# Transformer block on 8 cores: part 1 of the head pairs' transposes and its copy moved, longer fillers in the first norm

## Chip, cores, metric

One Trainium2 chip; the same program runs on its 8 cores, each on two of the 16 sequences, with nothing exchanged between them. The metric is the device time in microseconds of the slowest core. The page and the trace of a run are those of one profiled execution, taken on the slowest of its cores (here core 5).

## What is computed

A block of three layers on x, 16 sequences of 512 tokens and 128 features, all in fp32: half a mixture of experts, attention, half the same mixture again.

```python
x = x + 0.5 * ffn(layernorm(x))     # 32 experts of 64 hidden units, 8 taken per token, one shared expert
x = x + attention(layernorm(x))     # causal, 16 heads of 64, rotary embedding on q and k
x = x + 0.5 * ffn(layernorm(x))
# attention: out = softmax(mask(q k^T / 8)) v, then out @ W_out
```

## The kernel before

Each core holds its two sequences transposed (features on partitions) and goes through three stages, each engine with its own in-order instruction stream and semaphores between them. The order of the work is written out by hand in every stream.

**First norm.** Lines 1068 to 1077 of TensorE's stream: `center_mm(0)` subtracts the mean by a matmul, ScalarE squares and copies it, `var_mm(0)` sums the squares with eight one-column matmuls, VectorE and GpSimd make rstd, `rstd_mm(0)` spreads it by transposes, VectorE scales, `logits_mm(0)` and the first gate follow. Between them stand `keep_warm` (L700): matmuls of x_tile(0) into a bank that the gate overwrites, whose result nobody reads, of `KEEP_COLS` columns (L120: 256, 256, 256).

**First mixture layer.** Gate, up and down matmuls for the two sequences, with the weights streamed in at the start. Later steps begin the attention of head pair 0.

**Attention, head pairs 0 to 15** (two heads each, eight pairs a sequence). `head_pair(m)` in each stream. TensorE: the q projection of pair m+2 into qk_ps, one chunk of values into misc_ps (pairs 0 to 11; late, behind the k projection, in pairs 3, 4, 8 and 11), the transpose of the inverse row sums (`inverse_t`, L954), part 0 of the transposes of pair m's exponentials, score groups 0 and 1 of pair m+1 (L919), the k projection (L643 to 645), part 1 of the transposes (L945), score group 2, part 2, and `attend` (L967), which accumulates weights times values into misc_ps. In pairs 4, 8 and 12 (burst pairs) `inverse_t` comes right behind the q projection, and the output projection of the last four pairs (`out_burst`, L980) follows it.

A part of the transposes fills both banks weights_or_transposed and out_or_transposed (512 columns each in parts 0 and 1, 256 in part 2), and the next part waits until both are copied to e_cols. `ON_ACT` deals out the copies: part 0 and part 2 both to ScalarE (L1210), part 1 one to ScalarE and one to VectorE (L1688); in pairs 13 and 14 all are ScalarE's.

VectorE in pair m: the result of pair m-1 (`take_o`, L1702), the reciprocal of the row sums (L1692), the q projection (L1667 a product with the cosines, L1668 a shuffle), the inverse's copy (L1697), the maxima of score groups 0 and 1 of pair m+1 (L1679, one instruction and a short reading per block of rows), its copy of part 1, the k projection, the maxima of group 2. ScalarE: the values' copy (L1214), part 0, exponentials of group 0 (L1200), part 1, exponentials of group 1, part 2, exponentials of group 2. GpSimd rotates q and k (L1362, L1366).

**Work spread among the pairs.** Norm 3 (second sequence, for attention): centering matmul in pair 1, `var_mm` in pair 2 (`to_spare_bank`), rstd in pair 3. Norm 4 (first sequence, for the last layer): pairs 9, 10 and 11. Logits of the last layer's first sequence: pair 11, and its routing in small lots on VectorE in pairs 11 to 15. misc_ps is taken by values, centering, rstd, `out_burst` and attend in turn; variances 3 and 4 and the logits use columns from 128 of weights_or_transposed, so part 1 of pairs 2, 10 and 11 waits until VectorE has read them (L933 to L936).

**Last mixture layer.** As the first, then the output.

SP's queue issues the DMAs: weights at the start, and in the pairs the spread of the inverses (two per pair) and the return of saved weights.

Of the kernel before, what the change touches and what calls it, by code (L numbers as in the profile page):

```python
# [18 lines left out]
P = 128  # L19
# [97 lines left out]
W_T_AT = ((0, FIRST_WEIGHTED[0] - 1), (1, LAG), (3, 3))  # L117

WARM_COLS = (384, 384, 128)
KEEP_COLS = (256, 256, 256)  # L120

START_AT = (28, 30, 32, 34)
VALUES_AT = (30, 32, 34, 36)
# [146 lines left out]
def program(nc, dram, out_dram):  # L270
    with ExitStack() as ctx:
# [128 lines left out]
        def wbc_bank(k):  # L400
# [24 lines left out]
        o_ps = misc_ps  # L425
        norm_ps = (misc_ps, misc_ps, misc_ps, misc_ps, misc_ps, misc_ps)
        var_ps_at = [qk_ps[:, 0:SUB], misc_ps[:, 0:SUB], qk_ps[:, 0:SUB],
                     wbc_ps[:, P:P + SUB], wbc_ps[:, P:P + SUB], qk_ps[:, 0:SUB]]
        route_ps = (misc_ps, misc_ps, wbc_ps[:, P:2 * P], misc_ps)

        def w_t_ps(r):
            return (qk_ps if r == 2 else misc_ps)[0:SPLIT * E, :].bitcast(BF16)
# [4 lines left out]
        def x_tile(s):  # L437
            return x[:, s * T:(s + 1) * T]
# [84 lines left out]
        def on_act(m, part):  # L523

            return (0, 1) if m in ROUTED_IN else ON_ACT[part]

        def taken(m, part):

            return PARTS_OF_PAIR * m + part + 1
# [10 lines left out]
        with nc.Block() as block:  # L540
# [99 lines left out]
            def _(pe):  # L640
# [25 lines left out]
                def var_mm(n):  # L666

                    pe.wait_ge(squared, n + 1)
                    if n == 1:
                        pe.wait_ge(centered, n + 1)  # L670
                        pe.wait_ge(w_t_up, 1)
                        pe.wait_ge(rows_up, 1)
                    if n == 5:
                        pe.wait_ge(rows_up, 3)
                    if n in (3, 4):
                        pe.wait_ge(part_taken[0], taken(2 if n == 3 else 10, 0))
                    for j in range(SUB):
                        last = nc.tensor.matmul(var_ps_at[n][:, j:j + 1], sq[:, j * P:(j + 1) * P], mean_col[:],
                                                start=True, stop=True)
                    last.then_inc(var_ps, 1)  # L680
# [16 lines left out]
                    for cols in WARM_COLS:  # L697
                        nc.tensor.matmul(gate_ps[0][:, 0:cols], causal[:, 0:P], causal[:, 0:cols], start=True, stop=True)

                def keep_warm(cols):  # L700

                    nc.tensor.matmul(gate_ps[0][:, 0:cols], center[:], x_tile(0)[:, 0:cols], start=True, stop=True)


                def logits_mm(r):
                    pe.wait_ge(normed, NORM_OF_TURN[r] + 1)
                    if r == 1:

                        pe.wait_ge(w_t_up, 1)
                    if r == 2:  # L710
                        pe.wait_ge(part_taken[0], taken(11, 0))
                    for j in range(SUB):
                        last = nc.tensor.matmul(route_ps[r][:, j * E:(j + 1) * E],
                                                xn[NORM_OF_TURN[r] % 2][:, j * P:(j + 1) * P],
                                                w_router[:], start=True, stop=True)
                    last.then_inc(logits_ps, 1)
# [209 lines left out]
                def transposes(m, part):  # L926

                    if part == 0:
                        pe.wait_ge(exp_up, exps_done(m, 2))
                        if m == 0:  # L930
                            pe.wait_ge(lo_up, splits(SEQS * STEPS - 1))
                            pe.wait_ge(tile_done, SEQS)
                    if (m, part) in ((2, 1), (10, 1)):  # L933
                        pe.wait_ge(var_taken, 4 if m == 2 else 5)
                    if (m, part) == (11, 1):
                        pe.wait_ge(logits_taken, 3)  # L936
                    for h in range(2):
                        need(pe, part_taken[h], taken(m, part - 1))
                    blocks = [(k, j) for k in BANKS[part] for j in range(k, KB)]
                    for e in range(2):  # L940
                        for i, (k, j) in enumerate(blocks):
                            for h in range(2):
                                rows = slice(h * H, (h + 1) * H)
                                at = (e * len(blocks) + i) * H
                                last = nc.tensor.transpose(t_banks[h][:, at:at + H],  # L945
                                                           e_rows[m % 2][e][rows, P_AT[j] + k * P:P_AT[j] + (k + 1) * P],
                                                           ident[rows, rows])
                                if (e, i) == (1, len(blocks) - 1):
                                    last.then_inc(t_ps, 1)
# [47 lines left out]
                def to_spare_bank(m):  # L997

                    if m == 2:
                        var_mm(3)  # L1000
                    if m == 10:
                        var_mm(4)
                    if m == 11:
                        logits_mm(2)

                def more_values(m):
                    if m % BURST == 0 and m > 0:
                        pe.wait_ge(added, m // BURST)
                    elif m in (3, 11):
                        pe.wait_ge(normed, 4 if m == 3 else 5)  # L1010
                    elif m > 0:
                        pe.wait_ge(o_up, m)
                    else:
                        pe.wait_ge(w_hi_up, len(W_CASTS))
                        pe.wait_ge(w_lo_up, len(W_CASTS))
                        pe.wait_ge(v_up, V_LEAD)
                    values(V_LEAD + m, misc_ps)

                def head_pair(m):
# [19 lines left out]
                        scores(m + 1, 1)  # L1039
                    if last:  # L1040
                        gate_mm(GATES_AHEAD[1])
                    to_spare_bank(m)
                    if m + 2 < HEAD_PAIRS:
                        project(2 * (m + 2) + 1)
                    if V_LEAD + m < V_CHUNKS and late:
                        more_values(m)
                    if m in (1, 9):
                        center_mm(3 if m == 1 else 4)
                    if last:
                        w_t_mm(2)  # L1050
                    transposes(m, 1)
                    if more:
                        scores(m + 1, 2)
                    if last:
# [8 lines left out]
                        pe.wait_ge(added, m // BURST)  # L1063
                    if m in (1, 9):
                        pe.wait_ge(centered, 4 if m == 1 else 5)
                    attend(m)

                warm_up()
# [20 lines left out]
            def _(act):  # L1089
# [126 lines left out]
                def head_pair(m):  # L1216
# [16 lines left out]
                    if last:  # L1233
                        silu(GATES_AHEAD[1])
                        take_w_t(2)
                    if m in (1, 9):
                        center_out(3 if m == 1 else 4)
                    if EXPS_FIRST and more:
                        exps(m + 1, 1)
                    for h in on_act(m, 1):  # L1240
                        take_part(m, 1, h)
                    if V_LEAD + m < V_CHUNKS and late:
                        take_values(V_LEAD + m, misc_ps)
                    if not EXPS_FIRST and more:
# [163 lines left out]
            def _(dve):  # L1408
# [300 lines left out]
                def head_pair(m):  # L1709
# [17 lines left out]
                            take_part(m, 0, h)  # L1727
                    if more:
                        maxima(m + 1, 0)
                        maxima(m + 1, 1)  # L1730
                    if m == 12:
                        add_result(m // BURST - 1)
                    lot(m, "scored")
                    if m in (2, 10):
                        take_var(3 if m == 2 else 4)
                    for h in range(2):
                        if h not in on_act(m, 1):
                            take_part(m, 1, h)
                    if m + 2 < HEAD_PAIRS:
                        take_projection(2 * (m + 2) + 1)  # L1740
                    lot(m, "taken")
# [56 lines left out]
```

## Time and profile before

| | us |
|---|---|
| median of 3 runs | 360.55 (360.4 to 360.84) |
| the profiled execution: its own time | 360.57 |
| its span on the slowest core (5) | 358.8 |
| spans of the eight cores | 355.8 to 358.8 |

A timeline row says: start in us from the span's beginning, length in us, engine, line, operation, what it writes from what, shape, how many instructions are merged; in brackets the idle time ahead of it and what ended it. Matmuls are pipelined and their ends are modelled, so starts are surer than ends. The granted clock is a share of TensorE's full 2.4 GHz; 0.50 is 1.2 GHz.

### The profile page before, as it was taken

Reading aid. Unit: us, or ns where it says so; the run is one execution under the profiler, and the core shown is the slowest. Engines: PE = TensorE matmul, PEld = TensorE weight load, DVE = VectorE, ACT = ScalarE, POOL = GpSimd, SP = SyncE. Lnnn points to the kernel's source line nnn. Section 1 sums busy time; section 2 is a strip of 40 time slices with the busy share of each in tenths; the row PEclk is TensorE's granted clock in tenths of the full one; section 3 lists DMA queues with packets and bytes.
Section 4 is the critical chain, followed back from the end, with each engine's and each line's share of the span. In section 5 each row is a group of like instructions: output and inputs, shape, how many; then the busy total and the mean of one; then the engine's idle time right before and its main releaser. Section 6 shows DMA issues by size and latency. Waiting matters only on the chain.

```text
span 358.8 us, 6562 instructions; the slowest of 8 cores (355.8 to 358.8 us)
## 1 busy us (share of the span) xinstructions
PE 344.2 (96%) x2090; PEld 219.3 (61%) x2090; DVE 260.3 (73%) x781; ACT 206.2 (57%) x518; POOL 175.3 (49%) x143
## 2 busy tenths in 40 slices
PE   8999999999998999999999999998899999999996
PEld 4564566678765556555554556644455688775883
DVE  0486599669887878858886778779884457987564
ACT  3392122556757776747774786546794355545451
POOL 2517600278994545535555245535601186525860
PEclk9699999999999999999999999999999999999999
DMA  7941791389000101100011111212313750004620
GB/s 182 317 127 32 192 351 80 94 216 226 3 0 3 33 30 29 32 32 30 28 53 51 50 62 61 68 44 68 90 61 97 192 174 3 2 0 121 178 62 29
DMA packets 16834, 31.40 MB, mean 88 GB/s; under 512 B 3520, under 2 KB 5184, under 8 KB 16416
## 3 DMA queue, kind: packets, MB, share of 16 engines
q1 hardware_dynamic: 16080, 30.78, 29.3%
q8 instruction: 17, 0.28, 0.3%
q10 hardware_dynamic: 720, 0.20, 0.2%
q14 instruction: 17, 0.14, 0.1%
HBM read 26.97 MB, written 4.00 MB: 86 GB/s over the span
## 4 chain that ended last, share of the span: by engine, by line
PE 81%; ACT 8%; DVE 8%; issue 2%; POOL 0%; DVEq 0%; ACTq 0%; POOLq 0%
PE misc_ps L967 8%; PE weights_or_transposed L945 5%; PE up_or_scores L643 4%; PE out_or_transposed L815 4%; PE misc_ps L980 4%; PE gate_or_scores L643 4%; PE up_or_scores L645 4%; PE up_or_scores L644 4%; PE gate_or_scores L644 4%; PE gate_or_scores L645 4%; ACT stage L1200 3%; PE out_or_transposed L643 3%; PE out_or_transposed L644 3%; PE out_or_transposed L645 3%; PE up_or_scores L919 3%; PE gate_or_scores L919 3%
## 5 line engine op out<-in xcount | busy, mean ns | idle before, releaser
L1289 POOL TENSOR_TENSOR hidden_lo<-hidden,hidden_hi 128x512 fp32r<-128x512 f32 x44 | 57.2, 1301 | 75.3 <-ACT hidden_hi L1153 73.0
L1147 ACT ACTIVATE hidden<-gate_or_scores 128x512 f32<-128x512 f32 x60 | 35.9, 599 | 58.7 <-PE gate_or_scores L645 51.6
L1210 ACT COPY e_cols<-weights_or_transposed 128x512 f32<-128x512 f32 (+1 forms) x48 | 25.0, 520 | 32.6 <-PE out_or_transposed L945 31.8
L1629 DVE TENSOR_TENSOR up_or_scores<-hidden,up_or_scores 128x512 f32<-128x512 f32 x41 | 28.3, 691 | 21.2 <-PE up_or_scores L645 17.4
L1362 POOL TENSOR_TENSOR swapped<-swapped,rot_k 128x512 f32<-128x512 f32 x16 | 20.5, 1278 | 44.9 <-DVE swapped L1668 44.9
L967 PE MATMUL misc_ps<-e_cols,v 128*64 128x512 f32 (+3 forms) x256 | 38.6, 440 | 0.0
L1679 DVE CUSTOM_DVE_ANT_0 up_or_scores<-up_or_scores,causal 128x256 f32<-128x256 f32 (+2 forms) x64 | 30.1, 523 | 6.3 <-PE up_or_scores L919 6.2
L1153 ACT CAST hidden_hi<-hidden 128x512 fp32r<-128x512 f32 x44 | 26.8, 619 | 12.7 <-PE out_or_transposed L645 6.3
L1679 DVE CUSTOM_DVE_ANT_0 gate_or_scores<-gate_or_scores,causal 128x256 f32<-128x256 f32 (+2 forms) x64 | 30.2, 524 | 4.0 <-PE gate_or_scores L919 3.9
L643 PE MATMUL gate_or_scores<-xn_hi,w 128*128 128x512 f32 x61 | 31.3, 514 | 0.0
L1362 POOL TENSOR_TENSOR swapped<-swapped,rot_q 128x512 f32<-128x512 f32 x16 | 20.3, 1272 | 20.1 <-DVE swapped L1668 18.5
L967 PEld LDWEIGHTS misc_ps<-e_cols,v 128*64 128x64 f32 x256 | 15.9, 136 | 16.8 <-issue 14.9
L643 PE MATMUL up_or_scores<-xn_hi,w 128*128 128x512 f32 x60 | 25.2, 420 | 0.1
L1200 ACT ACTIVATE stage<-gate_or_scores,neg_max 128x384 f32<-128x384 f32 (+2 forms) x48 | 22.4, 497 | 3.8 <-DVE neg_max L1679 3.5
L1200 ACT ACTIVATE e_rows<-up_or_scores,neg_max 128x384 f32<-128x384 f32 (+2 forms) x48 | 22.3, 486 | 3.7 <-DVE neg_max L1679 3.1
L644 PE MATMUL gate_or_scores<-xn_lo,w 128*128 128x512 f32 x61 | 24.1, 395 | 0.0
L645 PE MATMUL gate_or_scores<-xn_hi,w 128*128 128x512 f32 x61 | 24.1, 394 | 0.0
L645 PE MATMUL up_or_scores<-xn_hi,w 128*128 128x512 f32 x60 | 23.7, 395 | 0.0
L644 PE MATMUL up_or_scores<-xn_lo,w 128*128 128x512 f32 x60 | 23.7, 394 | 0.0
L1668 DVE STREAM_SHUFFLE swapped<-qk_ps 128x512 f32<-128x512 f32 x32 | 23.6, 737 | 0.0
L919 PE MATMUL up_or_scores<-k,q 64*128 64x512 f32 (+3 forms) x128 | 22.3, 447 | 0.7 <-ACT e_rows L1200 0.7
L919 PE MATMUL gate_or_scores<-k,q 64*128 64x384 f32 (+3 forms) x128 | 22.3, 447 | 0.3 <-ACT stage L1200 0.3
(241 smaller groups left out, 886.5 us busy)
## 6 DMA issues: line engine op xcount, KB each, us to landing
v<-w_rows_scratch SPq DMA_DIRECT2D x62, 128.0 KB, 3.6
inv_bc<-inv_scratch SPq DMA_DIRECT2D x32, 128.0 KB, 2.9
own_tiles<-w_rows_scratch SPq DMA_DIRECT2D x28, 128.0 KB, 3.3
w_split_scratch<-w SPq DMA_DIRECT2D x3, 1024.0 KB, 9.3
w<-w_split_scratch SPq DMA_DIRECT2D x12, 256.0 KB, 3.1
stage<-in_w_ffn SPq DMA_DIRECT2D x2, 768.0 KB, 13.0
stage<-in_w_attn SPq DMA_DIRECT2D x3, 512.0 KB, 5.6
stage<-in_w_ffn SPq DMA_DIRECT2D x2, 576.0 KB, 9.5
```

Source lines behind the costliest of these rows:

```text
L643: nc.tensor.matmul(out, w_[0], x_[0], start=start, stop=False, skip_group_check=True)
L644: nc.tensor.matmul(out, w_[0], x_[1], start=False, stop=False, skip_group_check=True)
L645: return nc.tensor.matmul(out, w_[1], x_[0], start=False, stop=stop, skip_group_check=True)
L919: last = nc.tensor.matmul(s_bank(m, group, e)[:, S_AT[j]:S_AT[j] + (j + 1) * P], qk[0][m % 2][rows, j * P:(j + 1) * P], qk[1][m % 2][rows, ...
L967: last = nc.tensor.matmul(o_ps[e * D:(e + 1) * D, k * P:T], v[:, k, 2 * hp + e, :], e_cols[:, e, cols], start=(k == 0), stop=(part == 2), ...
L1147: nc.scalar.activation(hidden_at(k)[:], gate_ps[k % 2][:], ACT.Silu).then_inc(silu_done, 1)
L1153: copy(hidden_parts[k % PARTS][0][:], product(k)[:]).then_inc(hi_up, 1)
L1200: last = nc.scalar.activation(e_rows[m % 2][e][:, P_AT[j]:P_AT[j] + (j + 1) * P], s_bank(m, group, e)[:, S_AT[j]:S_AT[j] + (j + 1) * P], A ...
L1289: tt(lo[:], hidden_at(k)[:], hi[:].bitcast(F32), ALU.subtract).then_inc(lo_up, 1)
L1362: tt(swapped[kind][:], swapped[kind][:], rot[kind][:, T:], ALU.mult).then_inc(sin_up, 1)
L1629: nc.vector.tensor_mul(unweighted[:], h[:], up_bank(k)[:]).then_inc(up_used, 1)
L1679: last = nc.vector.tensor_tensor_reduce(minus_s, minus_s, causal[:, (KB - 1 - j) * P:], 1.0, -NEG, ALU.add, ALU.min, neg_max[m % 2][:, at: ...
```

## The change

The fillers get other widths, the middle one two pieces. TensorE issues part 1 of the transposes directly behind score group 1 in pairs 0 to 14, and the variance and logits matmuls behind the k projection and the late values. VectorE copies its half of part 1 between the maxima of groups 0 and 1. ScalarE makes its copy of part 1 ahead of the centering copies in pairs 1 and 9. Variances 3 and 4 go to misc_ps, so attend of pairs 2 and 10 waits until they are read; the logits go to columns 256 to 383 of weights_or_transposed, wait for ScalarE's copy of part 1, and part 2 of pair 11 waits until VectorE has read them.

```diff
--- before.py
+++ after.py
@@ -117,7 +117,7 @@
 W_T_AT = ((0, FIRST_WEIGHTED[0] - 1), (1, LAG), (3, 3))
 
 WARM_COLS = (384, 384, 128)
-KEEP_COLS = (256, 256, 256)
+KEEP_COLS = ((320,), (512, 384), (512,))
 
 START_AT = (28, 30, 32, 34)
 VALUES_AT = (30, 32, 34, 36)
@@ -425,8 +425,8 @@
         o_ps = misc_ps
         norm_ps = (misc_ps, misc_ps, misc_ps, misc_ps, misc_ps, misc_ps)
         var_ps_at = [qk_ps[:, 0:SUB], misc_ps[:, 0:SUB], qk_ps[:, 0:SUB],
-                     wbc_ps[:, P:P + SUB], wbc_ps[:, P:P + SUB], qk_ps[:, 0:SUB]]
-        route_ps = (misc_ps, misc_ps, wbc_ps[:, P:2 * P], misc_ps)
+                     misc_ps[:, 0:SUB], misc_ps[:, 0:SUB], qk_ps[:, 0:SUB]]
+        route_ps = (misc_ps, misc_ps, wbc_ps[:, 2 * P:3 * P], misc_ps)
 
         def w_t_ps(r):
             return (qk_ps if r == 2 else misc_ps)[0:SPLIT * E, :].bitcast(BF16)
@@ -673,7 +673,7 @@
                     if n == 5:
                         pe.wait_ge(rows_up, 3)
                     if n in (3, 4):
-                        pe.wait_ge(part_taken[0], taken(2 if n == 3 else 10, 0))
+                        pe.wait_ge(v_up, V_LEAD + (3 if n == 3 else 11))
                     for j in range(SUB):
                         last = nc.tensor.matmul(var_ps_at[n][:, j:j + 1], sq[:, j * P:(j + 1) * P], mean_col[:],
                                                 start=True, stop=True)
@@ -697,9 +697,10 @@
                     for cols in WARM_COLS:
                         nc.tensor.matmul(gate_ps[0][:, 0:cols], causal[:, 0:P], causal[:, 0:cols], start=True, stop=True)
 
-                def keep_warm(cols):
-
-                    nc.tensor.matmul(gate_ps[0][:, 0:cols], center[:], x_tile(0)[:, 0:cols], start=True, stop=True)
+                def keep_warm(pieces):
+
+                    for cols in pieces:
+                        nc.tensor.matmul(gate_ps[0][:, 0:cols], center[:], x_tile(0)[:, 0:cols], start=True, stop=True)
 
 
                 def logits_mm(r):
@@ -708,7 +709,7 @@
 
                         pe.wait_ge(w_t_up, 1)
                     if r == 2:
-                        pe.wait_ge(part_taken[0], taken(11, 0))
+                        pe.wait_ge(part_taken[0], taken(11, 1))
                     for j in range(SUB):
                         last = nc.tensor.matmul(route_ps[r][:, j * E:(j + 1) * E],
                                                 xn[NORM_OF_TURN[r] % 2][:, j * P:(j + 1) * P],
@@ -930,9 +931,7 @@
                         if m == 0:
                             pe.wait_ge(lo_up, splits(SEQS * STEPS - 1))
                             pe.wait_ge(tile_done, SEQS)
-                    if (m, part) in ((2, 1), (10, 1)):
-                        pe.wait_ge(var_taken, 4 if m == 2 else 5)
-                    if (m, part) == (11, 1):
+                    if (m, part) == (11, 2):
                         pe.wait_ge(logits_taken, 3)
                     for h in range(2):
                         need(pe, part_taken[h], taken(m, part - 1))
@@ -1039,16 +1038,18 @@
                         scores(m + 1, 1)
                     if last:
                         gate_mm(GATES_AHEAD[1])
-                    to_spare_bank(m)
+                    if more:
+                        transposes(m, 1)
                     if m + 2 < HEAD_PAIRS:
                         project(2 * (m + 2) + 1)
                     if V_LEAD + m < V_CHUNKS and late:
                         more_values(m)
+                    to_spare_bank(m)
                     if m in (1, 9):
                         center_mm(3 if m == 1 else 4)
                     if last:
                         w_t_mm(2)
-                    transposes(m, 1)
+                        transposes(m, 1)
                     if more:
                         scores(m + 1, 2)
                     if last:
@@ -1063,6 +1064,8 @@
                         pe.wait_ge(added, m // BURST)
                     if m in (1, 9):
                         pe.wait_ge(centered, 4 if m == 1 else 5)
+                    if m in (2, 10):
+                        pe.wait_ge(var_taken, 4 if m == 2 else 5)
                     attend(m)
 
                 warm_up()
@@ -1233,12 +1236,12 @@
                     if last:
                         silu(GATES_AHEAD[1])
                         take_w_t(2)
-                    if m in (1, 9):
-                        center_out(3 if m == 1 else 4)
                     if EXPS_FIRST and more:
                         exps(m + 1, 1)
                     for h in on_act(m, 1):
                         take_part(m, 1, h)
+                    if m in (1, 9):
+                        center_out(3 if m == 1 else 4)
                     if V_LEAD + m < V_CHUNKS and late:
                         take_values(V_LEAD + m, misc_ps)
                     if not EXPS_FIRST and more:
@@ -1727,15 +1730,16 @@
                             take_part(m, 0, h)
                     if more:
                         maxima(m + 1, 0)
+                    for h in range(2):
+                        if h not in on_act(m, 1):
+                            take_part(m, 1, h)
+                    if more:
                         maxima(m + 1, 1)
                     if m == 12:
                         add_result(m // BURST - 1)
                     lot(m, "scored")
                     if m in (2, 10):
                         take_var(3 if m == 2 else 4)
-                    for h in range(2):
-                        if h not in on_act(m, 1):
-                            take_part(m, 1, h)
                     if m + 2 < HEAD_PAIRS:
                         take_projection(2 * (m + 2) + 1)
                     lot(m, "taken")
```

## Rows read from the trace of the kernel before

**Rows 1.** The page: busy time of TensorE.
```profile
PE 344.2 (96%) x2090; PEld 219.3 (61%) x2090; DVE 260.3 (73%) x781; ACT 206.2 (57%) x518; POOL 175.3 (49%) x143
```

**Rows 2.** Spans and mean granted clocks of cores 3 and 5.
```profile
core 3: 357.3 us, clock 0.998
core 5: 358.8 us, clock 0.990
```

**Rows 3.** Busy time by stretch, core 5: stretch, TensorE busy, granted clock, DMA.
```profile
10.00:16.00 6.00, 6.00 (x18) 0.50 0.98 345
```

**Rows 4.** Timeline of TensorE, core 5, first norm.
```profile
7.25 1.05 PE L678 MATMUL qk_ps<-mean_col,sq 128*128 128x1 f32 x8 [0.21 <-ACT sq L1095]
...
8.17 0.68 PE L702 MATMUL gate_or_scores<-x,center 128*128 128x256 f32 x2
...
9.70 0.87 PE L690 MATMUL misc_ps<-ident,rstd 128*128 128x128 f32 x4 [0.85 <-issue]
...
10.36 1.06 PE L702 MATMUL gate_or_scores<-x,center 128*128 128x256 f32 x2
```

**Rows 5.** Timeline of TensorE, core 3, first norm.
```profile
8.70 0.62 PE L690 MATMUL misc_ps<-ident,rstd 128*128 128x128 f32 x4 [0.85 <-DMA w_router<-in_w_router]
...
10.10 1.08 PE L713 MATMUL misc_ps<-w_router,xn 128*128 128x32 f32 x8 [0.35 <-DVE xn L1428]
```

**Rows 6.** Timeline of TensorE, head pair 5 (start, length, what; brackets: idle time before).
```profile
166.26 0.86 PE L919 MATMUL gate_or_scores<-k,q 64*128 64x384 f32 x4
...
166.96 1.02 PE L919 MATMUL up_or_scores<-k,q 64*128 64x512 f32 x4
...
168.80 0.27 PE L945 MATMUL weights_or_transposed<-ident,e_rows 64*128 64x64 f32 x1
...
169.35 0.87 PE L919 MATMUL gate_or_scores<-k,q 64*128 64x256 f32 x8
...
170.42 0.24 PE L945 MATMUL weights_or_transposed<-ident,e_rows 64*128 64x64 f32 x1 [0.20 <-DVE e_cols L1688]
```

**Rows 7.** Timeline of TensorE, pairs 1 and 3.
```profile
126.71 0.87 PE L919 MATMUL gate_or_scores<-k,q 64*128 64x256 f32 x8
...
127.88 0.27 PE L945 MATMUL weights_or_transposed<-ident,e_rows 64*128 64x64 f32 x1 [0.30 <-ACT e_cols L1210]
...
151.88 0.27 PE L954 MATMUL gate_or_scores<-ident,inv_sum 128*8 128x128 f32 x1 [0.22 <-DVE inv_sum L1692]
```

**Rows 8.** Timeline of VectorE, head pair 5.
```profile
168.20 0.73 DVE L1679 CUSTOM_DVE_ANT_0 up_or_scores<-up_or_scores,causal 128x512 f32<-128x512 f32 x1
...
169.59 0.69 DVE L1688 COPY e_cols<-out_or_transposed 128x512 f32<-128x512 f32 x1
...
170.19 0.68 DVE L1667 TENSOR_TENSOR by_cos<-qk_ps,rot_k 128x512 f32<-128x512 f32 x1
...
171.43 0.43 DVE L1679 CUSTOM_DVE_ANT_0 gate_or_scores<-gate_or_scores,causal 128x256 f32<-128x256 f32 x1
...
173.95 0.20 DVE L1692 RECIPROCAL inv_sum<-row_sum 128x8 f32<-128x8 f32 x1
```

**Rows 9.** Timeline of TensorE, pairs 14, 6 and 7 to 8.
```profile
174.81 0.27 PE L954 MATMUL gate_or_scores<-ident,inv_sum 128*8 128x128 f32 x1
...
185.57 1.02 PE L919 MATMUL up_or_scores<-k,q 64*128 64x512 f32 x4
...
192.81 0.27 PE L954 MATMUL gate_or_scores<-ident,inv_sum 128*8 128x128 f32 x1
...
260.64 1.02 PE L919 MATMUL gate_or_scores<-k,q 64*128 64x512 f32 x4
...
261.50 0.22 PE L945 MATMUL weights_or_transposed<-ident,stage 64*128 64x64 f32 x1
```

**Rows 10.** Timeline of VectorE, pairs 8 and 12.
```profile
192.56 0.20 DVE L1692 RECIPROCAL inv_sum<-row_sum 128x8 f32<-128x8 f32 x1
...
244.68 0.68 DVE L1707 TENSOR_TENSOR x<-x,misc_ps 128x512 f32<-128x512 f32 x1
```

## The prediction

> **What bounds the kernel now.** I read the page first: TensorE is busy 96% of the span [rows 1], so time can only leave where it waits, runs at its lower clock, or does idle work. The view of the cores comes next: the slowest, core 5, has a span of 358.8 us, core 3 one of 357.3, and their mean clocks differ [rows 2]. The windows show where: from 10 to 16 us core 5 is granted 0.50, which is the 1.2 GHz level [rows 3]. Cores 0, 2, 5 and, more briefly, 7 lose it there, the others not. What core 5's TensorE did before the fall is in its timeline: eight one-column matmuls for the variance, a filler, 0.85 us of idle time, four transposes [rows 4]. Core 3 has the same pauses, 0.85 and 0.35 us, and keeps its clock [rows 5]; so these pauses sit near the edge, and which core falls is chance. The reader should see two prizes: a clock lost on the slowest cores early on, and whatever waits in the 16 head pairs.
>
> For the head pairs I read one whole pair on every engine. Pair 5 is a plain one. TensorE idles once: 0.20 us ahead of part 2 of the transposes, for VectorE's copy of part 1 [rows 6]. The row understates it. Starts tell more: the score matmuls of group 0 cover 384 columns and the next group starts 0.70 us later (166.26 to 166.96); group 2 covers the same number and part 2 starts 1.07 us after it (169.35 to 170.42). So the wait is worth **0.37 us a pair**, not 0.20. Part 1's transposes start at 168.80, the copy at 169.59, 0.79 later, and part 2 follows it at once. In pair 1 the same distance is 1.17 (126.71 to 127.88), for there ScalarE does its centering copies ahead of the part [rows 7].
>
> **The fillers.** 384 columns at the full clock take 0.70 us by the starts above, 1.82 ns a column. The first filler gains 64 columns (0.12 us); 0.21 us of idle time stand behind it [rows 4]: nothing. The second goes from 256 to 896, so 640 more, 1.17 us against 0.85 idle: 0.32 over. The third gains 256, 0.47 us against the 0.35 of core 3: 0.12 over [rows 5]. Together 0.44 us on the path of a core that kept its clock, at least nothing, since later waits for weights may hide it; I take 0.3. What it buys: the pause before the rstd transposes is full on every core, so I expect no core to fall. Then core 3 is the slowest, 358.8 - 357.3 = 1.5 us below core 5, and the stage is worth **1.5 - 0.3 = 1.2 us**.
>
> **Part 1 of the transposes, ahead of the k projection.** Nothing is added: the same 16 transposes, the same matmuls, no DMA. TensorE's order becomes scores 0, scores 1, part 1, k projection, scores 2, part 2. In pair 14, which has no k projection, part 1 already follows scores 1 directly: 0.86 us from start to start (260.64 to 261.50), with no wait for the copies of part 0 [rows 9]. So part 1 of pair 5 would start at 166.96 + 0.86 = 167.82 instead of 168.80, and its copy can start 0.79 later, at 168.61. The copy then has the k projection and scores 2 to hide behind, and the 0.37 us of TensorE go. Queued behind part 1 are now the k projection and scores 2, which wait for it if ScalarE is late with part 0.
>
> **VectorE's side** gives some of it back. Its maxima of group 0 end with the start of group 1's at 168.20 plus one reading, so it is free by 168.34; it then waits about 0.3 us for part 1, because the copy is next in its queue. Everything behind it moves. I add the chain from the start of scores 1 to the transpose of the next pair's inverse: 0.86 to part 1, 0.79 to the copy, 0.60 for it (169.59 to 170.19), 1.39 for the maxima of group 1 (168.20 to 169.59), 1.24 for taking the k projection (170.19 to 171.43), 2.52 to the reciprocal, through the last maxima and ScalarE's last exponentials (171.43 to 173.95) [rows 8], and 0.25 to TensorE (192.56 to 192.81) [rows 9, 10]. Sum **7.65 us**. Now that transpose comes 174.81 - 166.96 = 7.85 after scores 1 of pair 5 [rows 6, 9], and TensorE alone would bring it to 7.85 - 0.37 = 7.48. The chain decides: pair 5 gains 0.20. Pair by pair:
> - Pairs 0, 2, 4, 8 and 10 have as much or more TensorE work behind scores 1 (variance, rstd, late values), which covers the chain: 5 x 0.37 = 1.85.
> - Pairs 1 and 9: 1.17 - 0.70 = 0.47 each, 0.94, since ScalarE's copy of part 1 now comes ahead of its centering copies; attend waits for those, which end about as part 2 does.
> - Pairs 3 and 11: part 1 is copied ahead of the late values, so the exponentials end earlier and the 0.22 us wait before the next inverse goes too [rows 7]: 2 x 0.59 = 1.18. I take pair 11 as pair 3; its logits now run behind the values, into free columns.
> - Pairs 5 and 6: 2 x 0.20 = 0.40.
> - Pair 7: a burst pair follows, with no values ahead of the inverse, and the transpose comes 192.81 - 185.57 = 7.24 after scores 1 today [rows 9]. The chain says 7.65: **0.41 lost**.
> - Pair 12: as pair 5, but the result's addition lies in the chain, 0.68 long and about 0.60 between starts, as the copy of like length [rows 8, 10]: 8.25 against 7.85, 0.40 lost.
> - Pairs 13 to 15: both copies are ScalarE's, or nothing moves: 0.
>
> Sum 1.85 + 0.94 + 1.18 + 0.40 - 0.41 - 0.40 = **3.6 us**. Moving variance matmuls 3 and 4 and the logits between banks costs nothing by itself: same matmuls, and VectorE takes them before attend or part 2 asks. Their cover is the k projection and scores 2; without it, some 0.3 us each in three pairs.
>
> Bounds: the head gives at least 13 x 0.20 - 0.81 = 1.8 (the idle row alone, with both losses), at most 13 x 0.37 + 0.2 + 0.44 = 5.4 (no loss at all). The norm gives at most 1.5, and costs 1.3 if the clock falls all the same (below). The profiled execution took 360.57 us for a span of 358.8, so 1.8 lie around it; the median of the runs shown, 360.55, is the same number. Forecast: 360.57 - 1.2 - 3.6 = **355.8 us**.
>
> **The rivals.**
> - **The clock falls all the same (0.14).** One of eight cores is enough, since the slowest counts. Then the second filler costs 0.32, and the third, at half the clock, 2 x 0.47 = 0.94, with no pause left on core 5 to hide it [rows 4]: 1.3 us. 360.57 + 1.3 - 3.6 = 358.3. For it: core 5 fell with a filler on either side of the pause. Against: the new filler leaves no pause. The Trainium skill, "TensorE: Matmul & The Clock Gate", section "Why this matters for your kernels", warns of long idle gaps between bursts of matmuls; by that rule pauses as short as these would not cost the clock, the fillers could save nothing, and the time would be this rival's. The trace speaks against the rule here: core 5's longest pause was 0.85 us and its clock fell.
> - **The chain takes it back (0.10).** If the chain is 0.2 us longer than my sum in every pair (VectorE late, or a longer wait for part 1), pairs 5 and 6 gain nothing, pairs 7 and 12 lose 0.6 each, and the nine others keep about half of their 3.97: 2.0 - 1.2 = 0.8. Time 360.57 - 1.2 - 0.8 = 358.6. For it: VectorE really idles before the copy. Against: it does no more work than now, and my sum holds its wait already.
> - **Slower: TensorE waits for part 0 (0.06).** Part 1 needs both copies of part 0, ScalarE's. The k projection used to cover them; now only scores 0 and 1 do. If they come one copy late, 0.60 us, in 13 pairs, that is 7.8 us: 360.57 - 1.2 - 3.6 + 7.8 = 363.6. It decides from 4.8 / 13 = 0.37 us a pair. Against it stands pair 14, where part 1 starts on time.
> - **It does nothing (0.04).** Neither wait nor clock changes: 360.6.
>
> **How the numbers follow.** My forecast has 0.66, the rivals 0.14, 0.10, 0.06 and 0.04. The range reaches from 360.57 - 1.5 - 4.9 = 354.2 (norm at its best, the head without most of its losses) to 358.6, which takes in the first two rivals. A measurement of this kernel tells about 0.2%, 0.7 us, from no change: faster 0.89, same 0.05, slower 0.06.
>
> **What would show it.** In the profile after: a granted clock of 1.00 from 10 to 16 us on all cores and the slowest near 357.5 before the head's gain; part 1 directly behind scores 1, 0.86 later; part 2 0.70 behind scores 2 with no wait for VectorE; 7.65 us from scores 1 to the inverse's transpose in pairs 5 to 7, so a new or longer wait there for the reciprocal; pairs 7 and 12 longer than now. A core at 0.50, or a TensorE wait ahead of part 1 for ScalarE's copy, makes the prediction wrong.

## The result, and the profile after

The changed kernel takes **355.03 us** (median of 4 runs, 354.65 to 355.4) against 360.5 (4 runs, 360.4 to 360.84); the ratio is 0.985 (95% interval 0.983 to 0.986), 5.5 us less. The forecast was 355.8. The profiled execution took 355.4 us; its slowest core is now core 7. In some executions two or more cores of a die show a mean clock of 0.83 to 0.92, whatever the kernel (in the one with a trace, e7's, cores 2 and 3 were granted 0.81 from about 20 to 178 us and 1.00 after); these stand in no ratio or time below.

The view of the cores, after. Two of the eight:

```profile
core 5: 351.6 us, clock 0.999
core 7: 353.6 us, clock 1.000
```

The window from 10 to 16 us of core 7 (stretch; length, then busy time and instructions of TensorE, its weight loads, VectorE, ScalarE, GpSimd; granted clock; DMA share; GB/s):

```profile
10.00:16.00 6.00, 6.00 (x27) 3.85 (x26) 3.43 (x6) 3.53 (x7) 1.66 (x3) 1.00 0.80 222
```

No core falls to 0.50 any more [rows 2, 3]; all eight are granted 1.00 in this window, and TensorE is busy in all of it. TensorE's timeline of the first norm, core 7:

```profile
7.06 1.05 PE L678 MATMUL qk_ps<-mean_col,sq 128*128 128x1 f32 x8
7.97 1.75 PE L703 MATMUL gate_or_scores<-x,center 128*128 128x512 f32 x4
9.56 0.60 PE L690 MATMUL misc_ps<-ident,rstd 128*128 128x128 f32 x4
...
10.94 1.08 PE L714 MATMUL misc_ps<-w_router,xn 128*128 128x32 f32 x8
...
19.17 0.47 PE L643 MATMUL gate_or_scores<-xn_hi,w 128*128 128x512 f32 x1 [0.85 <-POOL w L1298]
```

The idle times ahead of the rstd transposes and of the logits are gone [rows 4, 5]. From the variance to the rstd transposes it is 2.50 us (7.06 to 9.56), where core 5 needed 2.45 [rows 4: 7.25 to 9.70]; from there to the logits 1.38, where core 3 needed 1.40 [rows 5]. So 896 columns more in these two stretches (640 and 256) cost 0.05 us at most. And 0.85 us are idle at 19.17 all the same, for a weight tile that GpSimd casts.

TensorE in pair 5, after:

```profile
162.28 0.27 PE L953 MATMUL up_or_scores<-ident,inv_sum 128*8 128x128 f32 x1
...
163.73 1.02 PE L920 MATMUL up_or_scores<-k,q 64*128 64x512 f32 x4
164.59 0.22 PE L944 MATMUL weights_or_transposed<-ident,e_rows 64*128 64x64 f32 x1
...
166.07 0.92 PE L920 MATMUL gate_or_scores<-k,q 64*128 64x256 f32 x8
166.82 0.22 PE L944 MATMUL weights_or_transposed<-ident,e_rows 64*128 64x64 f32 x1
...
167.16 2.37 PE L966 MATMUL misc_ps<-e_cols,v 128*64 128x512 f32 x16
...
171.21 0.27 PE L953 MATMUL gate_or_scores<-ident,inv_sum 128*8 128x128 f32 x1
```

From start to start, part 1 comes 0.86 us behind score group 1, part 2 comes 0.75 behind group 2 with nothing in brackets (1.07 before [rows 6]), and the next inverse's transpose comes 7.48 behind group 1 (7.85 before). VectorE in the same pair:

```profile
165.31 0.69 DVE L1691 COPY e_cols<-out_or_transposed 128x512 f32<-128x512 f32 x1 [0.20 <-PE out_or_transposed L944]
165.92 0.69 DVE L1682 CUSTOM_DVE_ANT_0 up_or_scores<-up_or_scores,causal 128x512 f32<-128x512 f32 x1
...
167.18 0.69 DVE L1670 TENSOR_TENSOR by_cos<-qk_ps,rot_k 128x512 f32<-128x512 f32 x1
...
168.41 0.44 DVE L1682 CUSTOM_DVE_ANT_0 gate_or_scores<-gate_or_scores,causal 128x256 f32<-128x256 f32 x1
...
170.95 0.20 DVE L1695 RECIPROCAL inv_sum<-row_sum 128x8 f32<-128x8 f32 x1 [0.62 <-ACT stage L1203]
```

To see where the gain lies I took the starts of the inverses' transposes as marks: one pair is from one to the next. Lengths in us, before on core 5, after on core 0, and the two experiments with VectorE's copy elsewhere (e3 on core 2, e4 on core 3). The cores of one execution agree within some hundredths, but for the exception below, pair 6 after:

| pair | 0 | 1 | 2 | 3 | 4 | 5 | 6 | 7 | 8 | 9 | 10 | 11 | 12 | 13 | 14 | sum |
|---|---|---|---|---|---|---|---|---|---|---|---|---|---|---|---|---|
| before | 9.44 | 10.28 | 9.97 | 9.63 | 13.63 | 9.30 | 9.31 | 8.69 | 13.56 | 10.27 | 9.97 | 10.54 | 12.74 | 9.30 | 8.35 | 155.0 |
| after | 9.01 | 10.24 | 9.42 | 8.99 | 13.07 | 8.92 | 9.02 | 9.02 | 13.02 | 10.11 | 9.41 | 9.69 | 12.97 | 9.20 | 8.35 | 150.4 |
| copy late | 9.22 | 10.12 | 9.42 | 8.99 | 13.07 | 9.22 | 9.21 | 8.61 | 13.01 | 10.11 | 9.42 | 9.70 | 12.75 | 9.21 | 8.36 | 150.4 |
| copy mid | 9.02 | 10.12 | 9.41 | 9.00 | 13.07 | 8.88 | 8.89 | 8.58 | 13.00 | 10.11 | 9.42 | 9.70 | 12.72 | 9.23 | 8.37 | 149.5 |

The pairs give 4.5 us. Pairs 7 and 12 lost 0.33 and 0.23. Pair 7's end, and attend and the next inverse of pair 12, in TensorE's timeline after:

```profile
182.12 1.02 PE L920 MATMUL up_or_scores<-k,q 64*128 64x512 f32 x4
...
189.59 0.27 PE L953 MATMUL gate_or_scores<-ident,inv_sum 128*8 128x128 f32 x1 [0.78 <-DVE inv_sum L1695]
...
240.92 2.37 PE L966 MATMUL misc_ps<-e_cols,v 128*64 128x512 f32 x16 [0.68 <-DVE x L1710]
...
244.80 0.27 PE L953 MATMUL up_or_scores<-ident,inv_sum 128*8 128x128 f32 x1 [0.61 <-DVE inv_sum L1695]
```

The second row shows the foreseen wait for the reciprocal, 7.47 behind group 1 (7.24 before). In pair 12 there are two: attend waits for the result's addition, and then the inverse waits as well. What comes before the pairs shows in the mark of pair 0 on the slowest core, before and then after:

```profile
112.56 0.27 PE L954 MATMUL gate_or_scores<-ident,inv_sum 128*8 128x128 f32 x1 [1.44 <-DVE inv_sum L1692]
```
```profile
111.52 0.27 PE L953 MATMUL gate_or_scores<-ident,inv_sum 128*8 128x128 f32 x1 [1.45 <-DVE inv_sum L1695]
```

1.04 us. Core 7 took 9.45 us in pair 6 and core 1 took 9.93, where the other six took 9.01 to 9.06: VectorE waited there for the spread of the inverses by DMA, 0.31 and 0.77 us. On core 1:

```profile
178.12 0.69 DVE L1705 TENSOR_TENSOR stage<-misc_ps,inv_bc 128x512 f32<-128x512 f32 x1 [0.77 <-DMA inv_bc<-inv_scratch]
```

No core of the kernel before waits so (9.30 or 9.31 on all eight). So on core 7 it is 1.04 + 4.5 - 0.4 = 5.1 of the 5.2 us between the two spans (358.8 and 353.6).

### The profile page after: what moved, and what is told of

The parts are those of the page before. It is cut to its first block, busy times and chain, and to the rows that moved or that the text cites. A ratio compares the mean times of both kernels' runs of the same rounds, so it can differ in the third digit from the quotient of the medians.

```text
span 353.6 us, 6566 instructions; the slowest of 8 cores (350.7 to 353.6 us)
## 1 busy us (share of the span) xinstructions
PE 339.4 (96%) x2092; PEld 220.1 (62%) x2092; DVE 259.8 (73%) x781; ACT 206.8 (58%) x518; POOL 175.2 (50%) x143
## 4 chain that ended last, share of the span: by engine, by line
PE 76%; DVE 7%; ACT 6%; DMA 5%; issue 3%; POOL 1%; ACTq 1%; DVEq 0%; SPq 0%; POOLq 0%
PE misc_ps L966 7%; PE up_or_scores L920 4%; PE up_or_scores L643 4%; PE out_or_transposed L816 4%; PE weights_or_transposed L944 4%; PE misc_ps L979 4%; PE gate_or_scores L920 4%; PE up_or_scores L645 4%; PE up_or_scores L644 4%; PE gate_or_scores L643 4%; DMA before<-in_before 4%; PE gate_or_scores L644 3%; PE gate_or_scores L645 3%; PE out_or_transposed L643 3%; PE out_or_transposed L645 3%; PE out_or_transposed L644 3%
## 5 line engine op out<-in xcount | busy, mean ns | idle before, releaser
L643 PE MATMUL gate_or_scores<-xn_hi,w 128*128 128x512 f32 x61 | 30.5, 500 | 0.9 <-POOL w L1298 0.9
L645 PE MATMUL gate_or_scores<-xn_hi,w 128*128 128x512 f32 x61 | 24.1, 394 | 0.0
```

The costliest lines, as they stand in the source:

```text
L643: nc.tensor.matmul(out, w_[0], x_[0], start=start, stop=False, skip_group_check=True)
L645: return nc.tensor.matmul(out, w_[1], x_[0], start=False, stop=stop, skip_group_check=True)
```

## The experiments

Ratios are to the kernel before, run beside each; the interval is 95%.

**e1_fillers.** The kernel before with the fillers alone.

```diff
-KEEP_COLS = (256, 256, 256)
+KEEP_COLS = ((320,), (512, 384), (512,))
...
```

> The kernel before with the longer fillers alone. Theory (two independent parts): every core keeps the full clock from 10 to 16 us, the head pairs are as before (sum of pairs 0 to 14 about 155.0 us), and the time falls by what is left of 5.5 us when the head's 4.5 are taken off, about 1.0 us: 359.5. Rival (the fillers did nothing for the slowest core, and the whole 5.5 us came from the head pairs): 360.5, with a core at 0.50 or without. Second rival (fillers cost what they do not hide, 0.44 us, and win the clock): 359.4 to 359.5, and rstd's transposes start 0.3 us later after the variance than the 2.45 us of before.

Measured 359.56, 0.9966 (0.9951 to 0.998): 1.1 us less. In its 11 runs none of the 88 core clocks is under 0.998; in the 15 of the kernel before beside it 67 of 120 are at 0.995 or less, at least two in each run. The pairs are as before (155.0). From the variance to the rstd transposes it is 2.51 us on its slowest core, so the second rival's 0.3 us of cost is not there. In these runs the fillers keep the clock on every core, and that is worth about 1.1 us.

**e2_head.** The changed kernel with fillers of the old widths.

```diff
-KEEP_COLS = ((320,), (512, 384), (512,))
+KEEP_COLS = ((256,), (256,), (256,))
```

> The changed kernel with the old fillers, 256 columns three times. Theory: three or four cores fall to 0.50 between 9 and 16 us as before, pairs 0 to 14 take 150.4 us as in the changed kernel, and the time is 360.5 - 4.5 = 356.0. Rival (the clock is not the fillers' doing): all cores at 1.00 and 355.0.

Measured 356.3 to 357.6, 0.9885 (0.9852 to 0.9917): 4.1 us less. The falls are back, 20 of 32 core clocks at 0.995 or less. The cores' view and the 10 to 16 us window of core 5:

```profile
core 3: 354.0 us, clock 0.990
...
core 5: 355.8 us, clock 0.986
```
```profile
10.00:16.00 6.00, 6.00 (x17) 4.12 (x18) 2.91 (x5) 2.28 (x4) 1.40 (x2) 0.50 0.90 244
```

1.2 by the ratio of e1 and 4.1 of e2 make 5.3 of the 5.5: within their intervals, which are 0.5 and 1.2 us to either side, the two halves of the change add up. Core 5 is no plain case: its pause ahead of the rstd transposes was 1.55 us, ended by the load of w_router.

**e7_middle_only.** Only the filler ahead of the rstd transposes is long.

```diff
-KEEP_COLS = ((320,), (512, 384), (512,))
+KEEP_COLS = ((256,), (512, 384), (256,))
```

> The changed kernel with only the second filler long (256; 512 and 384; 256). Theory (the pause ahead of the rstd transposes is what loses the clock): all cores at 1.00, and the logits start 0.1 us earlier, 355.0. Rival (the first and third are needed too): a core at 0.50 in some runs, 356 to 357.2.

Measured 355.0 to 355.5, 0.9835 (0.9819 to 0.9851), as the whole change; none of the 24 clocks of its three runs is under 0.998. The middle filler is enough by itself; whether the other two would do without it was not run. The Trainium skill ("TensorE: Matmul & The Clock Gate", section "Why this matters for your kernels") advises against long idle gaps between bursts of matmuls. Taken as the only thing that costs the clock, that rule makes the pause of 0.85 us [rows 4] harmless; the runs disagree, and they decide. Whether it was the pause itself, or that the work around it is one-column matmuls and transposes, these runs don't tell apart.

**e8_longer.** Another 512 columns in the middle filler.

```diff
-KEEP_COLS = ((320,), (512, 384), (512,))
+KEEP_COLS = ((320,), (512, 512, 384), (512,))
```

> The changed kernel with a second filler of 1408 columns instead of 896. From the variance matmuls to the rstd transposes it is 2.50 us now, 2.45 before the change, so 896 columns are nearly hidden. Theory: 512 more columns at 1.67 to 1.82 ns lie open, 0.85 to 0.93 us: 3.35 to 3.4 us between the two, and the time grows by 0.9 less what later waits for weights hide, 355.5 to 355.9. Rival (the slowest core waits for its weights anyway): 355.0.

Measured 355.06, 0.9839 (0.9826 to 0.9852): no change of the time. TensorE's timeline, core 7:

```profile
7.28 1.07 PE L678 MATMUL qk_ps<-mean_col,sq 128*128 128x1 f32 x8
...
10.65 0.60 PE L690 MATMUL misc_ps<-ident,rstd 128*128 128x128 f32 x4
...
19.38 0.47 PE L643 MATMUL gate_or_scores<-xn_hi,w 128*128 128x512 f32 x1
```

The columns do cost 0.87 us where they stand (3.37 from variance to rstd, against 2.50), but at 19.17 the changed kernel waited 0.85 us for GpSimd's cast of a weight tile, and here there is no wait: from the variance to this matmul it is 12.10 us, against 12.11. GpSimd's timeline of the changed kernel, core 7, says what the cast stood behind:

```profile
15.44 0.46 POOL L1315 TENSOR_TENSOR score<-silu_logit,inv_logit 128x128 f32<-128x128 f32 x1 [4.26 <-DMA before<-in_before]
...
16.40 2.63 POOL L1298 TENSOR_TENSOR w<-stage,w 128x1152 fp32r<-128x1152 f32 x1
```

The load of the table `before` for the routing lands at 15.4; the score waits for it, and the cast is queued behind. On the slowest core of the changed kernel's execution a load sets the pace here, and filler ahead of it is free up to that wait. The other cores do pay: the median of the eight marks of pair 0 is 110.84 us with the longer filler and 109.96 without. The time does not show it, since the slowest core alone counts.

**e3_copy_late.** The changed kernel with VectorE's copy back behind both groups of maxima.

```diff
                     if more:
                         maxima(m + 1, 0)
+                        maxima(m + 1, 1)
                     for h in range(2):
                         if h not in on_act(m, 1):
                             take_part(m, 1, h)
-                    if more:
-                        maxima(m + 1, 1)
```

> The changed kernel with VectorE's copy of part 1 back behind both groups of maxima; TensorE's order stays new. Theory (the copy's place decides, TensorE's order only makes room): the copy cannot start before 2.6 us after scores 1, part 2 waits for it as before, 3.4 to 3.5 us after scores 1 in pair 5 against 3.03 now; most of 0.37 us in each of pairs 0 to 12 comes back, but pairs 7 and 12 lose nothing, since VectorE does not idle ahead of the copy: 355.0 + 3.5 = 358.5. Rival (TensorE's order alone gives the gain): 355.0 to 355.3, no wait ahead of part 2.

Measured 355.10, 0.9837 (0.9809 to 0.9865): **the same as the change**, and my theory fell. TensorE in pair 5:

```profile
163.32 1.02 PE L920 MATMUL up_or_scores<-k,q 64*128 64x512 f32 x4
...
165.66 0.92 PE L920 MATMUL gate_or_scores<-k,q 64*128 64x256 f32 x8
166.69 0.24 PE L944 MATMUL weights_or_transposed<-ident,e_rows 64*128 64x64 f32 x1
...
171.09 0.27 PE L953 MATMUL gate_or_scores<-ident,inv_sum 128*8 128x128 f32 x1
```

Part 2 waits again in such a plain pair, 1.03 behind group 2 instead of 0.75, and the next inverse comes at 7.77. But only pairs 0, 5, 6, 7 and 12 are plain. In the others up to pair 11 values, variance, centering or logits stand ahead of part 2 and cover a late copy, so their lengths are those of the change. And pairs 7 and 12 get back 0.41 and 0.22, pair 1 0.12, which pays for the 0.70 that pairs 0, 5 and 6 lose.

**e4_copy_mid.** The copy between the two heads' maxima of group 1.

```diff
-                def maxima(m, group):
+                def maxima(m, group, heads=(0, 1)):
...
-                    for e in range(2):
+                    for e in heads:
...
                         maxima(m + 1, 0)
+                        maxima(m + 1, 1, (0,))
                     for h in range(2):
                         if h not in on_act(m, 1):
                             take_part(m, 1, h)
                     if more:
-                        maxima(m + 1, 1)
+                        maxima(m + 1, 1, (1,))
```

> The changed kernel with the copy one step further back: between the maxima of the two heads of group 1. VectorE then has work for the 0.2 to 0.3 us that it waits for part 1 now. Theory: the copy ends 0.65 us later than now less the wait, 2.9 us after scores 1, just ahead of part 2 (3.03), and everything behind it comes 0.2 to 0.3 earlier: pairs 0, 6, 7 and 12 gain 0.1 to 0.3 each, together 0.8: 354.2. Rival (part 2 now waits for the copy again): pairs 2 to 5 and 8 to 11 0.1 longer each, 355.5 or more.

Measured 353.73, 0.9801 (0.9771 to 0.9832). VectorE in pair 7, core 1:

```profile
181.94 0.73 DVE L1682 CUSTOM_DVE_ANT_0 up_or_scores<-up_or_scores,causal 128x512 f32<-128x512 f32 x1
...
182.59 0.69 DVE L1691 COPY e_cols<-out_or_transposed 128x512 f32<-128x512 f32 x1
183.19 0.69 DVE L1682 CUSTOM_DVE_ANT_0 up_or_scores<-up_or_scores,causal 128x512 f32<-128x512 f32 x1
```

With one head's maxima ahead of it the copy waits for nothing and is still in time for part 2. The pairs come to 149.5, each at or near the better of its two values above: 0.9 us less than after, where the time fell by 1.3. No core of this trace waits for the DMA in pair 6; that this is the rest is not shown.

**e10_copy_only.** The kernel before with VectorE's copy moved between the maxima, TensorE's order as it was (pairs 2, 10 and 11 excepted).

```diff
                     if more:
                         maxima(m + 1, 0)
+                    if m not in (2, 10, 11):
+                        for h in range(2):
+                            if h not in on_act(m, 1):
+                                take_part(m, 1, h)
+                    if more:
                         maxima(m + 1, 1)
...
-                    for h in range(2):
-                        if h not in on_act(m, 1):
-                            take_part(m, 1, h)
+                    if m in (2, 10, 11):
+                        for h in range(2):
+                            if h not in on_act(m, 1):
+                                take_part(m, 1, h)
```

> The kernel before with only VectorE's copy of part 1 moved between the maxima of groups 0 and 1 (in pairs 2, 10 and 11 it stays, since part 1 waits there for VectorE's later work); TensorE's order is old. Theory (the copy's place is no gain by itself, and a loss as long as part 1 comes behind the k projection): the copy starts 2.63 us after scores 1 in pair 5 as now, the maxima of group 1 behind it, and the next inverse comes 2.63 + 0.60 + 1.30 + 1.24 + 2.52 + 0.25 = 8.5 us after scores 1 instead of 7.85; about 0.65 us lost in some ten pairs, 366 to 367. Rival (VectorE has room for the wait): 360.5 to 361.

Measured 369.2, 1.0233 (1.0218 to 1.0248): 8.4 us more. Pair 5, VectorE, then TensorE:

```profile
172.89 0.69 DVE L1688 COPY e_cols<-out_or_transposed 128x512 f32<-128x512 f32 x1 [1.38 <-PE out_or_transposed L945]
```
```profile
176.41 0.65 PE L967 MATMUL misc_ps<-e_cols,v 128*64 128x256 f32 x4 [0.34 <-ACT e_cols L1210]
...
178.77 0.27 PE L954 MATMUL gate_or_scores<-ident,inv_sum 128*8 128x128 f32 x1
```

VectorE stands idle 1.38 us for a part 1 that TensorE issues only behind the k projection; maxima and exponentials come later by that, attend waits for ScalarE's late copies, and the pair takes 10.09 instead of 9.30. The fifteen pairs take 163.4, the whole 8.4. The theory had the sign and too small a size: it put 0.65 us on some ten pairs, and eight pairs lose 0.53 to 1.02 and pairs 7 and 12 1.39 and 1.26. So this half of the change is harmful alone and about neutral in company.

**e9_center_first.** The changed kernel with ScalarE's centering copies ahead of its copy of part 1 in pairs 1 and 9.

```diff
+                    if m in (1, 9):
+                        center_out(3 if m == 1 else 4)
                     for h in on_act(m, 1):
                         take_part(m, 1, h)
-                    if m in (1, 9):
-                        center_out(3 if m == 1 else 4)
```

> The changed kernel with ScalarE's centering copies ahead of its copy of part 1 again, in pairs 1 and 9. Theory (the copy's place there is worth what pairs 1 and 9 gained, 0.02 to 0.17 each): part 2 waits for ScalarE, attend 0.3 to 0.4 us later after scores 1, pairs 1 and 9 at 10.5 instead of 10.24 and 10.1: 355.6. Rival (attend waits for the centering copies anyway, so their place does not matter): 355.0 and pairs 1 and 9 as they are or 0.1 shorter.

Measured 356.1 to 356.8, 0.9871 (0.9855 to 0.9888). Pairs 1 and 9 take 10.89 and 10.78 instead of 10.24 and 10.11; TensorE in pair 1:

```profile
127.58 0.27 PE L944 MATMUL weights_or_transposed<-ident,e_rows 64*128 64x64 f32 x1 [0.80 <-ACT e_cols L1213]
```

The loss is twice the 0.3 to 0.4 us that I expected. Moving that copy ahead was needed, 0.65 us a pair, but only to keep what the pair had, not for the 0.47 that I had counted. The profile of the changed kernel shows why; ScalarE and then TensorE in pair 1:

```profile
124.03 0.59 ACT L1213 COPY e_cols<-weights_or_transposed 128x512 f32<-128x512 f32 x1
125.43 0.60 ACT L1098 ACTIVATE sq<-misc_ps 128x512 f32<-128x512 f32 x1 [0.81 <-PE misc_ps L664]
...
126.39 0.71 ACT L1203 ACTIVATE stage<-up_or_scores,neg_max 128x512 f32<-128x512 f32 x1
```
```profile
124.37 1.02 PE L664 MATMUL misc_ps<-x,center 128*128 128x512 f32 x2
...
126.60 2.58 PE L966 MATMUL misc_ps<-e_cols,v 128*64 128x512 f32 x16
```

The centering matmul now stands behind part 1 as well as the k projection. ScalarE waits 0.81 us for it, and only then come the squares, the exponentials of group 1 and part 2's copies. Attend needs the centering copies and so starts 0.18 later than part 2 would let it (0.52 behind part 2's start, where pair 5 has 0.34), and it lasts 2.58 instead of 2.37.

**e5_add_early.** The changed kernel with pair 12's addition at the start of the pair, as in 4 and 8.

```diff
-                    if m in (4, 8):
+                    if m in (4, 8, 12):
...
-                    if m == 12:
-                        add_result(m // BURST - 1)
```

> The changed kernel with VectorE's addition of the third output burst at the start of pair 12, as in pairs 4 and 8, instead of behind the maxima of group 1. VectorE idles 0.65 us there, the addition is 0.69 long. Theory (in pair 12 the addition stands in the way of attend and of the chain to the next inverse): attend comes 4.18 us after scores 1 less 0.25, with no wait for the addition, and pair 12 takes 12.35 us instead of 12.95; 354.4. Rival (the maxima of group 0 come as much later as the addition is long): pair 12 stays at 12.9, 355.0.

Measured 354.2 to 354.8, 0.9814 (0.98 to 0.9829); pair 12 takes 12.35 instead of 12.97. Attend comes 0.77 earlier (8.31 behind the pair's mark instead of 9.08), so it was the addition that it had waited for.

**e6_both.** e4 and e5 together.

> The copy between the two heads' maxima of group 1, and the addition at the start of pair 12. Theory: the gains add up but for the 0.2 us of pair 12 that both claim: pairs 0 to 14 take 149.5 - 0.5 = 149.0 us, time 353.2. Rival (pair 12 is bound by TensorE or ScalarE after one of them): 353.7, as with the copy alone.

Measured 353.06, 353.20 and 353.35, 0.978 (0.9763 to 0.9796). TensorE in pair 12:

```profile
238.96 2.37 PE L966 MATMUL misc_ps<-e_cols,v 128*64 128x512 f32 x16
...
242.72 0.27 PE L953 MATMUL up_or_scores<-ident,inv_sum 128*8 128x128 f32 x1 [0.50 <-DVE inv_sum L1695]
```

Attend no longer waits, and the pair takes 12.09. This version beats both kernels, the changed one by some 2 us. The gains of e4 and e5 add up: the pairs come to 148.8, where 149.0 was expected.

## Why the prediction came out as it did

The time was 0.8 us above the result and the main mechanism held: TensorE's waits in the pairs gave most, the kept clock the rest. Its steps one by one:

- **The clock and the norm: held, the price mis-sized.** No core fell (e1, and e2 the other way). The fillers' cost was put at 0.3; the trace has 0.05. The step was the 0.32 for the second filler: it set the added columns against an idle figure of 0.85, which counts from a modelled end. From start to start the stretch had 1.53 us of room (8.17 to 9.70 [rows 4]), and 896 columns take 1.59 (7.97 to 9.56). The gain is 1.04 at the mark of pair 0, where 1.2 was forecast: the two slowest cores after, 4 and 7, wait for the load of `before`, 0.92 and 0.85 us, which my sum, made from core 3, didn't hold. The next core has its mark at 110.86, 0.66 earlier than core 7.
- **Part 1 0.86 behind group 1, no wait for part 0: held** in pair 5 (163.73 to 164.59). It is 0.93 in pairs 0, 1 and 6, again with nothing in brackets. The rival with the late part 0 has nothing for it.
- **The wait of 0.37 ahead of part 2: held in size.** Part 2 comes 0.75 behind group 2 instead of 1.07, and 0.05 more is gained between group 1 and group 2 (2.39 to 2.34).
- **The chain of 7.65: mis-sized.** It measures 7.48: 0.86 to part 1, 0.72 to the copy (0.79 forecast), 0.61 for it, 1.26 for the maxima (1.39), 1.23 for the k projection (1.24), 2.54 to the reciprocal (2.52) and 0.26. The 0.79 was no time from part 1 to the copy: before, the copy came right behind the maxima in VectorE's queue [rows 8]. 7.48 is also what the prediction gave TensorE alone, so in pair 5 the chain takes nothing back: 0.38 gained, not 0.20, and 0.29 in pair 6. A shorter chain makes the losses smaller too: 0.33 in pair 7 (0.41 forecast) and 0.23 in pair 12 (0.40).
- **Pair 12: a waiter left out.** I let the addition delay only the reciprocal. Attend waits for it too, 0.68 us.
- **Pairs 1 and 9, 0.94 forecast: failed**, 0.04 and 0.16 came. The step was that attend waits for centering copies which end about as part 2 does. It left out that the centering matmul moves behind part 1, and ScalarE's work with it.
- **The pairs with extra work: under-sized.** 2, 4, 8 and 10 gave 0.54 to 0.56 instead of 0.37, 3 and 11 0.64 and 0.85 instead of 0.59. Pair 13 gave 0.10 instead of nothing. By the starts, between group 1 and group 2 another 0.14 to 0.19 goes in 2, 10 and 11, and between part 2 and the next inverse 0.18 in 4 and 8, 0.14 of it inside attend (2.45 to 2.31 us to the next projection). ScalarE's work comes earlier there, as I had counted in pairs 3 and 11 only; no run tests that as the cause.

Head 4.5 instead of 3.6 (pairs 1 and 9 -0.7, the others +1.7), norm 1.0 instead of 1.2, and pair 6 of core 7 takes back 0.4, which no term held. The misses partly cancel: that the time came within 0.8 us is in part luck. **What I gave the credit to was wrong in one point**: I took VectorE's copy between the maxima as the partner that makes part 2 start on time. e3 shows that the whole gain comes with VectorE's copy in its old place, from TensorE's order (and ScalarE's in pairs 1 and 9, by e9), and e4 that the copy's best place is one instruction later.

## What to carry to other kernels

When a producer is moved earlier in one in-order queue, ask for each consumer how far it should follow: moved too far it idles at the head of its queue (1.38 us in pair 5 of e10), and the right slot is the first at which its data are there. Count a wait only in the stages where nothing else covers it, and for a step that moves list every engine that is fed by what moves behind it. Filler matmuls in a dependent, sparse stretch can keep TensorE's clock at no cost as long as they fit the pause, and a single filler in the right place may do.

## What the runs showed of the hardware

- TensorE's clock fell to 0.50 in the window from 10 to 16 us, behind a stretch of one-column matmuls, transposes and short fillers whose longest pause was 0.85 us (1.55 on core 5 of e2), on two to seven of the eight cores in each run, others each time. With 896 columns or more in that pause no mean clock was under 0.998 in any counted run of nine kernels, and with 256 it fell in every run of three (before, e2, e10). The hold is not perfect: in the executions that stand in no ratio, core 5 in one of e5 shows 0.990 and cores 0 and 1 in one of e8 show 0.986; no trace of them was kept, so where they fell is open.
- In the head pairs all eight cores, before and after, kept a granted clock of 1.00 with TensorE busy 96% of the span.
- Cores with equal clocks reach the mark of pair 0 at different times within one execution (109.03 on core 3, 111.52 on core 7 after); on core 7 the wait for a weight cast behind a late load is 0.85 us of that, and the rest was not traced.
- A DMA that is in time on most cores can be late on some. In pair 6 VectorE waited 0.31 to 0.95 us for the spread of the inverses on two to four cores in the traces of the changed kernel, e5, e7, e8 and e9, and on none in those of the kernel before, e1, e2 (whose head pairs are those of the changed kernel), e3, e4, e6 and e10; core 0 of e6 waited 0.82 us for the same transfer in pair 0. Why was not traced.
